# Clock-holding matmuls in the gaps of a self-attention's start, written to the free half of the output bank

## The chip, the cores and the metric

The kernel runs on one Trainium2 chip as one program on eight cores, each with its own part of the data. The metric is the device time of one execution in microseconds, taken on the slowest of the eight cores. A core has a matrix engine (TensorE, in the rows PE; its weight loads are PEld), a vector engine (DVE), a scalar engine (ACT), GpSimd (POOL) and a queue engine (SP). The matrix engine's clock is granted at one of two levels, 2.4 GHz (written 1.00) or 1.2 GHz (0.50).

## The reference

Eight layers are applied to x of shape (2, 1024, 256): four attentions, each followed by a feed-forward part. The change touches the second of them only, a self-attention with 32 heads of 8 features:

```python
xn = (x - mu) / jnp.sqrt(var + 1e-05) * ln_g + ln_b
q = (xn @ wq).reshape(B, S, H, hd)          # H = 32, hd = 8
k = (xn @ wk).reshape(B, S, H, hd)
v = (xn @ wv).reshape(B, S, H, hd)
att = jnp.einsum('bqhd,bkhd->bhqk', q, k) / np.float32(np.sqrt(hd))
p = jax.nn.softmax(att, axis=-1)
o = jnp.einsum('bhqk,bkhd->bqhd', p, v).reshape(B, S, D) @ wo + x
```

## The kernel before, in words

Each core owns 256 of a batch's 1024 rows as queries; keys and values are made of all 1024. The program is cut into regions; region "s" holds this self-attention, its output product and a small expert network (L967 is its first product). Within a region each engine runs a list of instructions written out by hand, and engines meet through semaphores only.

The function `self_attention` works in 8 groups of 4 heads and in 8 steps a group, 64 steps in all. A **step** is four score matmuls (L1461 before the change) into PSUM banks 0 to 3, one exponential of 1024 elements on ACT (L1512), and, two steps later, four matmuls of exponentials by values (`values`, L1447) into columns 0 to 255 of bank 4. Beside the steps run **misc jobs** in banks 5 to 7, in turn. A job of kind **unit** (L1374) computes scores of one head once more with queries on the partitions, and DVE takes their maximum over 512 keys (L1561); 16 units make a group. DVE then folds the maxima (L1565, L1569), a **turn** (L1378) transposes them, and DVE adds them to the queries (L1573), so that the exponentials cannot overflow. A **back** (L1382) transposes a group's output. A job waits until DVE has freed its bank, three jobs back (`misc_free`). Two units go with each step, and they run 20 ahead.

The preparation ahead of the steps makes keys and queries, splits them into rounded parts, and then issues the jobs of `misc_steps[0]`: units 0 to 17, turn 0, units 18 and 19, 21 jobs in all. Behind each second one, up to the sixteenth, stands the value product of 128 keys (`values_of`, L1423). The last five jobs (units 16 and 17, the turn, units 18 and 19) have nothing beside them. Step 0 then waits for the turned maxima (`qm_ready`).

Bank 4 has 512 columns. The outputs use columns 0 to 255, which DVE zeroes in the preparation (the third count of `vector_set`); columns 256 to 511 are not used.

`hold_clock` issues matmuls of constants whose result nobody reads, 128 by 128 each, into a bank that is free. It is called at twelve or so other places, mostly where a normalisation leaves the matrix engine idle. Each such matmul is two rows in the trace, as all matmuls of plain float32 are.

Of the kernel before, what the change touches and what calls it, by code (L numbers as in the profile page):

```python
# [22 lines left out]
P = 128  # L23
# [3 lines left out]
TB = S // PARTS  # L27
# [19 lines left out]
NKC = S // P  # L47
# [107 lines left out]
    return TB if width == TA else P  # L155


def hold_clock(pe, m, count, bank):


    for _ in range(count):
        pe.matmul(m.ps[:, bank, 0:P], m.mean_w[:, :], m.ones[:, 0:P], start=True, stop=True)  # L162


def layer_norm(r, m, name, src, dst, width, src_ready, gain=None, shift=None, linear_of=None, plus=None, plus_ready=always, plus_gain=None,
# [43 lines left out]
    def tensor(pe):  # L209
        if linear_of:  # L210
            operand, operand_ready, weight, _ = linear_of
            w = weight.get(pe) if isinstance(weight, Part) else m.weight(pe, *weight)
            for c in chunks:
                operand_ready(pe, (c + 1) * CW)
                if c >= 2:
                    pe.wait_ge(ready, per * (c - 1))
                for j in range(KD):
                    for k in range(KD):
                        mm = pe.matmul(m.ps[:, 4 + KD * (c % 2) + j, 0:CW], w[:, k, j * P:(j + 1) * P], operand[:, k, at(c)],  # L219
                                       start=k == 0, stop=k == KD - 1)  # L220
                mm.then_inc(projected, 1)
            if width == TB:
                hold_clock(pe, m, 3, 3)

        for c in chunks:
            pe.wait_ge(halved, c + 1)
            pe.matmul(m.ps[:, c, 0:CW], m.mean_w[:, :], sq[:, c, 0, :], start=True, stop=True).then_inc(mean, 1)
        if meanwhile:
            meanwhile(pe)
        elif width == TB:  # L230
            hold_clock(pe, m, 3, 3)

        for c in chunks:
            pe.wait_ge(folded, c + 1)
            pe.matmul(m.ps[:, c, 0:CW], m.mean_w[:, :], sq[:, c, 0, :], start=True, stop=True).then_inc(var, 1)  # L235
        if width == TB:
            hold_clock(pe, m, 4, 3)
# [994 lines left out]
def self_attention(r, m, src, dst, room):  # L1232
# [65 lines left out]
    def bank(job):  # L1298
        return 5 + at_job[job] % MISC

    def unit(U):

        un = U % UNITS
        return U // UNITS, un // (2 * UNITS // HG) * 2 + un % 2, un // 4 % NQ, un // 2 % 2

    def of_step(step):

        within = step % NKC
        return step // NKC, (within % 2 * 2, within % 2 * 2 + 1), (within // 2 * 2, within // 2 * 2 + 1)

    def of_head(j):
        return slice(ROWS * j, ROWS * (j + 1))
# [41 lines left out]
    def tensor(pe):  # L1354
        wk, wq, wv = (m.weight(pe, "s", f"w{w}") for w in "kqv")

        def do(job):
            what, n = job
            at = at_job[job]
            to = m.ps[:, bank(job)]  # L1360
            if at >= MISC:
                pe.wait_ge(misc_free, at - MISC + 1)
            if what == "unit":
                g, j, i, half = unit(n)
                if n == 0:
                    pe.wait_ge(q_taken, 1)
                elif n % UNITS == 0:
                    pe.wait_ge(q_in[trip_of[g]], 16)
                if n == 0:
                    pe.wait_ge(keys_low, 1)  # L1370
                    pe.wait_ge(keys_high, 1)
                elif n % UNITS == 0:
                    pe.wait_ge(k_in[fetch_of[g]], 16)
                mm = pe.matmul(to, qg[of_head(j), g, i * P:(i + 1) * P], kk[of_head(j), g, half * BANK:(half + 1) * BANK], start=True, stop=True)  # L1374
            if what == "turn":
                pe.wait_ge(max_ready, n + 1)
                for i in range(NQ):
                    mm = pe.transpose(to[:, i * P:(i + 1) * P], mt[:, n % 2, i, :], m.ident[:, :])  # L1378
            if what == "back":
                pe.wait_ge(o_evac, n + 1)  # L1380
                for i in range(NQ):
                    mm = pe.transpose(to[:, i * P:(i + 1) * P], o[:, n % 2, i * P:(i + 1) * P], m.ident[:, :])  # L1382
            mm.then_inc(misc_full, 1)
# [29 lines left out]
        def values_of(kc):  # L1413

            if kc < 2:
                pe.wait_ge(k_low, 2 + kc + 1)
            elif kc < 4:
                pe.wait_ge(keys_low, 1)
                pe.wait_ge(keys_high, 1)
            else:  # L1420
                pe.wait_ge(v_evac, kc - 3)
            for k in range(KD):
                mm = pe.matmul(m.ps[:, kc % 4, 0:D], src[:, k, kc * P:(kc + 1) * P], wv[:, k, :], start=k == 0, stop=k == KD - 1)  # L1423
            mm.then_inc(v_full, 1)
# [8 lines left out]
        for n, job in enumerate(misc_steps[0]):  # L1433
            do(job)
            if n % 2 == 1 and n // 2 < NKC:
                values_of(n // 2)

        def values(step):
            g, kc = step // NKC, step % NKC
            pe.wait_ge(exp_done, 2 * (step // 2) + 2)  # L1440
            if kc == 0:
                if g == 0:
                    pe.wait_ge(vector_set, 3)
                else:
                    pe.wait_ge(o_evac, g)
            for j in range(HG):
                mm = pe.matmul(m.ps[ROWS * j:ROWS * j + COLS, 4, 0:TB], vg[:, kc, g * HG + j, :], pr[:, step // 2 % 2, kc % 2, j, :],  # L1447
                               start=kc == 0, stop=kc == NKC - 1)
            mm.then_inc(pv, 1)

        pe.wait_ge(v_evac, NKC)
        for step in range(STEPS):
            g, heads, keys = of_step(step)
            if step % NKC == 0:
                pe.wait_ge(qm_ready, g + 1)
            if step >= 2:
                pe.wait_ge(exp_done, step - 1)

            for part, kc in enumerate(keys):
                for row, j in enumerate(heads):  # L1460
                    mm = pe.matmul(m.ps[:, 2 * (step % 2) + row, part * TB:(part + 1) * TB], kk[of_head(j), g, kc * P:(kc + 1) * P],  # L1461
                                   qm[of_head(j), g % 2, :], start=True, stop=True)
            mm.then_inc(s_full, 1)
            for job in misc_steps[1 + step]:
                do(job)
            if step >= 2:
                values(step - 2)
        values(STEPS - 2)
# [57 lines left out]
    def vector(dve):  # L1526
# [28 lines left out]
        for n, job in enumerate(misc):  # L1555
# [20 lines left out]
            if what == "back":  # L1576
# [6 lines left out]
                dve.sem_inc(misc_free, 1)  # L1583

    part = Part(lambda eng, end: eng.wait_ge(attended, 1), sync, tensor, vector, scalar, gpsimd)

    part.room = pr[:, 0].rearrange("p a h q -> p (a h q)")
# [316 lines left out]
```

## Time and profile before

| | us |
|---|---|
| median of 3 runs | 684.05 (683.19 to 685.95) |
| the profiled execution | 684.11 |
| its span on the slowest core (core 6) | 682.3 |
| spans of the eight cores | 676.9 to 682.3 |
| PE busy on core 6 | 600.5 (88%) |
| DVE busy on core 6 | 460.2 (67%) |
| ACT busy on core 6 | 331.9 (49%) |

The times and the rows come from one profiled execution, and a span runs from a core's first to its last instruction. A matmul's row includes about 0.17 us after its last column has gone in, so rows overlap and a busy share of PE is not its throughput. "Granted clock" in a table of stretches is the mean level over the stretch.

### The profile page before, as it was taken

What the parts mean: (1) busy time and instruction counts of PE and PEld (TensorE: products, weight loads), DVE (VectorE), ACT (ScalarE), POOL (GpSimd) and SP (SyncE); (2) the same over time, 40 slices, a digit from 0 to 9 for tenths busy, and PEclk for the clock granted to TensorE, in tenths of its full rate; (3) what the DMA queues carried; (4) which work ended last, traced back from release to release, by engine and by line L of the source; (5) the groups of instructions that cost most, each with busy time, mean ns of one, the idle gap of its engine ahead of it and who ended that gap; (6) DMA issues with size and microseconds to landing.
All of it is one profiled execution on the core that took longest, in us unless ns stands there. A gap on an engine that the chain in (4) does not pass through costs nothing. (4 is left out here: it accounts for less than half of the span.)

```text
span 682.3 us, 12127 instructions; the slowest of 8 cores (676.9 to 682.3 us)
## 1 busy us (share of the span) xinstructions
PE 600.5 (88%) x4684; PEld 479.7 (70%) x4684; DVE 460.2 (67%) x892; ACT 331.9 (49%) x646; POOL 233.4 (34%) x199
## 2 busy tenths in 40 slices
PE   6958987997799999998948799999598899998985
PEld 4636767994454444447736799999478899997774
DVE  3395657777668799950485866767856776766557
ACT  3235533334623577785305556663136666653351
POOL 3280050005510000000350569892803689850011
PEclk9879997998897699998969799999799899999997
DMA  8913000000057200000753066464230266530000
GB/s 246 276 53 125 2 0 1 1 1 1 1 160 270 104 1 2 1 2 1 238 145 124 1 194 217 147 233 138 78 124 2 82 229 210 163 124 1 1 1 15
DMA packets 43823, 63.39 MB, mean 93 GB/s; under 512 B 7699, under 2 KB 36214, under 8 KB 43446
## 3 DMA queue, kind: packets, MB, share of 16 engines
q1 hardware_dynamic: 43766, 62.62, 28.3%
q8 instruction: 37, 0.61, 0.4%
q14 instruction: 20, 0.16, 0.1%
HBM read 58.87 MB, written 5.05 MB: 94 GB/s over the span
## 5 line engine op out<-in xcount | busy, mean ns | idle before, releaser
L865 POOL TENSOR_TENSOR f_w1l<-raw,f_w1h 128x512 fp32r<-128x512 f32 x56 | 70.8, 1295 | 77.8 <-ACT f_w1h L837 77.7
L909 DVE CAST f_hh<-ps 128x256 fp32r<-128x256 f32 x128 | 53.9, 421 | 49.8 <-ACT ps L853 48.9
L1561 DVE TENSOR_REDUCE self_mp<-ps 128x1 f32<-128x512 f32 x128 | 81.1, 684 | 8.9 <-PE ps L1374 6.6
L771 PE MATMUL ps<-f_hh,f_w2h 128*128 128x256 f32 x256 | 74.5, 291 | 8.2 <-DVE f_hl L911 8.2
L1512 ACT ACTIVATE self_pr<-ps 128x1024 f32<-128x1024 f32 x64 | 65.3, 1024 | 30.5 <-PE ps L1461 30.5
L853 ACT ACTIVATE ps<-ps,vec_sb 128x256 f32<-128x256 f32 x96 | 43.0, 448 | 66.5 <-PE ps L773 66.4
L871 POOL TENSOR_TENSOR f_w2l<-raw,f_w2h 128x512 fp32r<-128x512 f32 x56 | 71.0, 1296 | 9.5 <-ACT f_w2h L841 9.5
L771 PE MATMUL ps<-f_xh,f_w1h 128*128 128x256 f32 x256 | 73.6, 287 | 0.1
L772 PE MATMUL ps<-f_xl,f_w1h 128*128 128x256 f32 x256 | 73.3, 286 | 0.0
L773 PE MATMUL ps<-f_xh,f_w1l 128*128 128x256 f32 x256 | 73.3, 286 | 0.0
L772 PE MATMUL ps<-f_hl,f_w2h 128*128 128x256 f32 x256 | 73.3, 286 | 0.0
L773 PE MATMUL ps<-f_hh,f_w2l 128*128 128x256 f32 x256 | 73.3, 286 | 0.0
L911 DVE TENSOR_TENSOR f_hl<-ps,f_hh 128x256 fp32r<-128x256 f32 x128 | 54.3, 424 | 4.4
L771 PEld LDWEIGHTS ps<-f_hh,f_w2h 128*128 128x128 f32 x256 | 49.9, 195 | 10.0 <-DVE f_hl L911 9.7
L771 PEld LDWEIGHTS ps<-f_xh,f_w1h 128*128 128x128 f32 x256 | 50.0, 195 | 0.2 <-DVE f_xl L880 0.2
L773 PEld LDWEIGHTS ps<-f_xh,f_w1l 128*128 128x128 f32 x256 | 50.0, 195 | 0.0
L772 PEld LDWEIGHTS ps<-f_xl,f_w1h 128*128 128x128 f32 x256 | 50.0, 195 | 0.0
L772 PEld LDWEIGHTS ps<-f_hl,f_w2h 128*128 128x128 f32 x256 | 50.0, 195 | 0.0
L773 PEld LDWEIGHTS ps<-f_hh,f_w2l 128*128 128x128 f32 x256 | 50.0, 195 | 0.0
L608 POOL MEMSET xb_val<- 77x512 f32 x1 | 0.5, 521 | 142.4 <-POOLq L96 142.4
L1447 PE MATMUL ps<-self_pr,self_vg 128*16 128x256 f32 x512 | 43.7, 417 | 1.2 <-ACT self_pr L1512 0.6
L853 ACT ACTIVATE ps<-ps 128x256 f32<-128x256 f32 x64 | 23.5, 367 | 40.9 <-PE ps L773 40.7
(341 smaller groups left out, 1402.9 us busy)
## 6 DMA issues: line engine op xcount, KB each, us to landing
raw<-in_f_w SPq DMA_DIRECT2D x38, 1024.0 KB, 8.2
raw<-in_fa_w SPq DMA_DIRECT2D x2, 1024.0 KB, 10.5
self_kk<-self_keys SPq DMA_DIRECT2D x1, 2048.0 KB, 10.7
f_gate<-gates SPq DMA_DIRECT2D x2, 1024.0 KB, 7.2
bias_table<-bias_by_offset SPq DMA_DIRECT2D x2, 616.0 KB, 7.1
x_all<-in_xT SPq DMA_DIRECT2D x2, 512.0 KB, 6.4
square_a_sb<-in_square_a SPq DMA_DIRECT2D x1, 1024.0 KB, 10.5
square_slots<-in_square_s SPq DMA_DIRECT2D x1, 1024.0 KB, 15.1
```

Source lines behind the costliest of these rows:

```text
L608: pool.memset(val[:, :, :], 0.0).then_inc(val_set, 1)
L771: pe.matmul(out, st_h, mv_h, start=first, stop=False)
L772: pe.matmul(out, st_h, mv_l, start=False, stop=False)
L773: return pe.matmul(out, st_l, mv_h, start=False, stop=last)
L853: act.activation(hidden, hidden, func, bias=bias).then_inc(h_raw, 1)
L865: pool.tensor_tensor(piece1(w1l[:, e % slots], q), piece1(raw1(e), q), piece1(w1h[:, e % slots], q).bitcast(F32), ALU.subtract).then_inc(w ...
L871: pool.tensor_tensor(piece2(w2l[:, e % slots], q), piece2(raw2(e), q), piece2(w2h[:, e % slots], q).bitcast(F32), ALU.subtract).then_inc(w ...
L909: dve.tensor_copy(hh[:, f % RING, :], hidden).then_inc(h_high, 1)
L911: dve.tensor_tensor(hl[:, f % RING, :], hidden, hh[:, f % RING, :].bitcast(F32), ALU.subtract).then_inc(h_split, 1)
L1447: mm = pe.matmul(m.ps[ROWS * j:ROWS * j + COLS, 4, 0:TB], vg[:, kc, g * HG + j, :], pr[:, step // 2 % 2, kc % 2, j, :], start=kc == 0, sto ...
L1512: act.activation(pr[:, step // 2 % 2, :, heads[0]:heads[0] + 2, :].rearrange("p k h q -> p h k q"), m.ps[:, 2 * (step % 2):2 * (step % 2) ...
L1561: dve.tensor_reduce(mp[:, g % 2, i, j, half:half + 1], source, AX, ALU.max).then_inc(misc_free, 1)
```

## The change

`hold_clock` gets a parameter for the first column. In the preparation, after each of the five jobs that have no value product beside them, two such matmuls are issued, into columns 256 to 383 of bank 4, behind a wait for the third count of `vector_set`. In steps 0 and 1, three are issued behind the step's units. From step 2 on, where the first values go into bank 4, nothing is added. Nothing else is moved.

```diff
-def hold_clock(pe, m, count, bank):
+def hold_clock(pe, m, count, bank, column=0):
 
     for _ in range(count):
-        pe.matmul(m.ps[:, bank, 0:P], m.mean_w[:, :], m.ones[:, 0:P], start=True, stop=True)
+        pe.matmul(m.ps[:, bank, column:column + P], m.mean_w[:, :], m.ones[:, 0:P], start=True, stop=True)
...
             do(job)
             if n % 2 == 1 and n // 2 < NKC:
                 values_of(n // 2)
+            elif n >= 2 * NKC:
+                pe.wait_ge(vector_set, 3)
+                hold_clock(pe, m, 2, 4, TB)
...
             for job in misc_steps[1 + step]:
                 do(job)
+            if step < 2:
+                hold_clock(pe, m, 3, 4, TB)
             if step >= 2:
                 values(step - 2)
```

On TensorE, from the last value product (L1423) to the scores of step 0 (L1461), this stands before the change: units are L1374, the turn is L1378.

```order
L1423 MATMUL ps<-square_slots,u 128x256
L1374 MATMUL ps<-self_kk,self_qg 128x512 [waits self_k_in0,self_q_in0,self_misc_free]
L1374 MATMUL ps<-self_kk,self_qg 128x512 [waits self_misc_free]
L1378 MATMUL ps<-ident_sb,self_mt 128x128 [waits self_max_ready,self_misc_free]
L1378 MATMUL ps<-ident_sb,self_mt 128x128
L1374 MATMUL ps<-self_kk,self_qg 128x512 [waits self_misc_free] x2
L1461 MATMUL ps<-self_qm,self_kk 128x256 [waits self_qm_ready,self_v_evac]
```

The same place after the change, from the turn on; L162 is the matmul of `hold_clock`, and the scores are now L1464.

```order
L1378 MATMUL ps<-ident_sb,self_mt 128x128 [waits self_max_ready,self_misc_free]
L1378 MATMUL ps<-ident_sb,self_mt 128x128
L162 MATMUL ps<-ones,mean_w 128x128 [waits self_vector_set]
L162 MATMUL ps<-ones,mean_w 128x128
L1374 MATMUL ps<-self_kk,self_qg 128x512 [waits self_misc_free]
L162 MATMUL ps<-ones,mean_w 128x128 [waits self_vector_set]
L162 MATMUL ps<-ones,mean_w 128x128
L1374 MATMUL ps<-self_kk,self_qg 128x512 [waits self_misc_free]
L162 MATMUL ps<-ones,mean_w 128x128 [waits self_vector_set]
L162 MATMUL ps<-ones,mean_w 128x128
L1464 MATMUL ps<-self_qm,self_kk 128x256 [waits self_qm_ready,self_v_evac]
```

Six matmuls now stand between the turn and the scores of step 0; four more stand ahead of the turn. In steps 0 and 1 on TensorE, after the change:

```order
L1374 MATMUL ps<-self_kk,self_qg 128x512 [waits self_misc_free] x2
L162 MATMUL ps<-ones,mean_w 128x128 x3
L1464 MATMUL ps<-self_qm,self_kk 128x256 x4
L1374 MATMUL ps<-self_kk,self_qg 128x512 [waits self_misc_free] x2
L162 MATMUL ps<-ones,mean_w 128x128 x3
L1464 MATMUL ps<-self_qm,self_kk 128x256 [waits self_exp]
```

The units keep their order; three matmuls stand between a step's units and the next step's scores.

## Rows read from the trace of the kernel before

**Rows 1.** The page of core 6: busy us and share of the span.

```profile
PE 600.5 (88%) x4684; PEld 479.7 (70%) x4684; DVE 460.2 (67%) x892; ACT 331.9 (49%) x646; POOL 233.4 (34%) x199
```

**Rows 2.** The list of cores: span and mean granted clock.

```profile
core 1: 678.0 us, clock 0.926
...
core 4: 682.1 us, clock 0.919
core 5: 680.7 us, clock 0.932
core 6: 682.3 us, clock 0.930
core 7: 679.7 us, clock 0.924
```

**Rows 3.** Stretches of core 6: length, busy (count) of each engine, granted clock, DMA.

```profile
200.00:210.80 10.80, 10.71 (x44) 6.11 (x43) 9.51 (x16) 2.57 (x7) 0.00 (x0) 1.00 0.69 247
210.80:213.10 2.30, 1.73 (x7) 0.68 (x6) 2.13 (x6) 0.38 (x1) 0.00 (x0) 1.00 1.02 410
...
214.40:226.80 12.40, 12.31 (x76) 5.26 (x76) 9.11 (x17) 6.34 (x7) 0.00 (x0) 0.50 0.62 216
226.80:234.80 8.00, 8.00 (x58) 2.95 (x56) 5.22 (x9) 4.41 (x5) 0.00 (x0) 0.50 0.01 2
...
240.80:252.30 11.50, 11.49 (x118) 5.15 (x117) 10.99 (x22) 8.43 (x9) 0.00 (x0) 1.00 0.01 1
313.40:316.60 3.20, 2.78 (x14) 2.49 (x12) 1.16 (x4) 0.60 (x1) 0.00 (x0) 0.50 0.00 0
```

**Rows 4.** Timeline of PE, core 6, the gap: start, length, instructions, idle before.

```profile
210.74 0.51 PE L1374 MATMUL ps<-self_kk,self_qg 32*128 32x512 f32 x2
211.63 0.41 PE L1378 MATMUL ps<-ident_sb,self_mt 128*128 128x128 f32 x2 [0.39 <-DVE self_mt L1569]
212.12 1.09 PE L1374 MATMUL ps<-self_kk,self_qg 32*128 32x512 f32 x2
213.14 0.50 PE L1461 MATMUL ps<-self_qm,self_kk 32*128 32x256 f32 x4
```

**Rows 5.** Timeline of PE, core 6: the turns of groups 1 to 3.

```profile
226.82 0.69 PE L1378 MATMUL ps<-ident_sb,self_mt 128*128 128x128 f32 x2
240.76 0.44 PE L1378 MATMUL ps<-ident_sb,self_mt 128*128 128x128 f32 x2
252.30 0.44 PE L1378 MATMUL ps<-ident_sb,self_mt 128*128 128x128 f32 x2
```

**Rows 6.** Timeline of PE, core 4: the turns of groups 1 to 3.

```profile
225.38 0.69 PE L1378 MATMUL ps<-ident_sb,self_mt 128*128 128x128 f32 x2
242.74 0.69 PE L1378 MATMUL ps<-ident_sb,self_mt 128*128 128x128 f32 x2
256.71 0.44 PE L1378 MATMUL ps<-ident_sb,self_mt 128*128 128x128 f32 x2
```

**Rows 7.** Timeline of PE, core 5, a normalisation: eight clock-holding matmuls.

```profile
99.89 1.95 PE L162 MATMUL ps<-ones,mean_w 128*128 128x128 f32 x16
```

**Rows 8.** Stretch of core 5 right behind them, columns as in rows 3.

```profile
101.80:103.20 1.40, 0.03 (x1) 0.00 (x0) 1.40 (x1) 0.53 (x1) 1.40 (x1) 1.00 0.00 0
```

**Rows 9.** Timeline of DVE, core 6, the gap.

```profile
211.39 1.28 DVE L1561 TENSOR_REDUCE self_mp<-ps 128x1 f32<-128x512 f32 x2
```

**Rows 10.** Groups by line, DVE, core 6, 240.8 to 252.3: busy, mean ns, idle.

```profile
L1561 DVE TENSOR_REDUCE self_mp<-ps 128x1 f32<-128x512 f32 x17 | 10.8, 684 | 0.4
```

**Rows 11.** Timeline of PE: the tail on core 6, then on core 1.

```profile
308.79 1.06 PE L1447 MATMUL ps<-self_pr,self_vg 128*16 128x256 f32 x16 [0.56 <-ACT self_pr L1512]
316.66 0.60 PE L967 MATMUL ps<-n,raw 128*128 128x128 f32 x3 [0.47 <-DVE n L403]
309.34 1.06 PE L1447 MATMUL ps<-self_pr,self_vg 128*16 128x256 f32 x16 [0.57 <-ACT self_pr L1512]
315.89 0.35 PE L967 MATMUL ps<-n,raw 128*128 128x128 f32 x1 [0.48 <-DVE n L403]
```

## The prediction

> **What bounds the kernel now.** I read the page first: PE is busy for 88% of the span, DVE for 67% [rows 1]. Busy PE is not the whole story here, because the granted clock of TensorE has two levels, 1.00 (2.4 GHz) and 0.50 (1.2 GHz). Next the list of cores: core 6 ends last at 682.3 us, core 4 at 682.1, and cores 1, 4 and 7 have a lower mean clock (0.926, 0.919, 0.924) than the others (0.930 and more) [rows 2]. Then the table of stretches through the self-attention: on core 6 the clock is 1.00 in the preparation and in the gap (200.0 to 213.1), and 0.50 from 214.4 to 234.8 [rows 3]. The same table of the other cores shows all eight falling between 209 and 214 us; five come back some 20 us later, as core 6, and cores 1, 4 and 7 some 37 us later, as core 4. That is the difference in mean clock above.
>
> What the slow clock costs is read from the distance between two "turn" transposes (L1378), which stand once in every group of eight steps. On core 6 they start at 211.63, 226.82, 240.76 and 252.30 [rows 4, 5]: 15.2 us wholly slow, 13.9 partly slow, 11.5 at full clock. The later groups repeat the 11.5. On core 4 the starts are 225.38, 242.74 and 256.71 [rows 6], so 17.4 and 14.0; the turn's own row shows the level too, 0.69 us at half clock and 0.44 at full. In a full-clock group DVE is busy 10.99 of 11.50 us, in the slow stretch 9.11 of 12.40 [rows 3]: at full clock the loop is bound by DVE's maxima, at half clock by PE. So extra PE work in a full-clock group costs little, and the clock is worth 3.7 us a group or more.
>
> What PE did before the clock fell: in the gap of core 6 it ran two score units, waited 0.39 us for DVE's fold, ran the two transposes, two more units, and then the scores of step 0 [rows 4]. In 210.8 to 213.1 it was busy 1.73 of 2.30 us with 7 matmuls, against 10.71 of 10.80 us with 44 ahead of it [rows 3].
>
> **The change, part by part.**
>
> *Ten matmuls in the gap.* After each of the five jobs behind the last value product stand two matmuls of 128 columns, each of them two rows in the trace. Sixteen such rows in a row take 1.95 us [rows 7], so 0.12 us a row and 0.24 a matmul: 2.4 us of PE work. Would they hold the clock? The nearest row: on core 5 these same matmuls are nearly all that PE does from 99.9 to 103.2 (1.90 us of them, then 0.03 of 1.40), and the clock stays at 1.00 throughout [rows 7, 8]. The gap would be denser than that: 1.73 us of busy time plus 2.4 us in a stretch that grows by about 1.3. So I expect the clock to hold on all cores.
>
> What lies on the path: the four after the two units before the turn (0.96 us) go where PE waited 0.39 us for DVE anyway; they put the transposes back by about 0.5 us, but DVE is then busy with two maxima until 212.67 (211.39 plus 1.28) and takes the turn's result only behind them [rows 9], so this is hidden. The six behind the turn and the two units (1.46 us, of which nothing lies in a wait) put back the scores of step 0, and with them unit 20, which PE issues after them. Before, that unit's maximum could start when DVE was through with the two before it, at 213.14 plus 2 x 0.63 = 214.4 (0.63 us a maximum at full clock: 10.8 us for 17 [rows 10]). Before, the unit stood right behind the scores of 213.14, which take 0.50 [rows 4], and was done sooner than that, near 214.0. Now it is done at about 214.0 + 1.46 = 215.5, and up to 215.9 with the reloading of weights between unlike matmuls (my estimate for the six changes of weights). DVE starves for some 1.3 us, once.
>
> *Six matmuls in steps 0 and 1.* 3 x 0.24 = 0.73 us each. They stand behind the units of their step, and DVE has two maxima of 0.63 to do meanwhile, so they are hidden, if the clock is up. In steps from 2 on nothing is added; at full clock the loop holds by itself, since core 6 stays at 1.00 in 240.8 to 252.3 without any [rows 3].
>
> *The wait.* Each pair in the gap waits for the zeroing of the output bank, which DVE does in the preparation, ahead of the first maxima. It costs nothing but the pause in loading weights that I put into the 1.3. Queued behind it are the units and scores that only PE issues.
>
> Bounds of the holds' cost: from below 0 (all within waits); from above all 32 rows on the path, 3.9 us. I take 1.3, the starvation above.
>
> *What the clock gives.* Group 0 at full clock without the holds: from 213.14 DVE has 14 maxima and the fold (0.35) before turn 1, 14 x 0.63 + 0.35 = 9.2, so turn 1 at about 222.4 instead of 226.82, a gain of 4.4, less 1.3 for the holds: 3.1. Group 1: 13.9 to 11.5, 2.4. From then on core 6 is as before. On core 4 it is 3.1 + 5.9 + 2.4 = 11.4, so this core ends near 670.7 and drops out of the race.
>
> *The tail.* Behind the last step comes a chain of short work. On core 6 the clock falls there again (the last row of [rows 3]), and from the last value matmuls to the first expert matmul (L967) it takes 316.66 - 308.79 = 7.9 us; on core 1, which keeps its clock, 315.89 - 309.34 = 6.55 [rows 11]. The five cores with the short slow stretch all show the longer tail, the other three the shorter. Core 6 arrives 5.5 us earlier now, at another moment, which is about as likely to be any as the same; the three cores that kept the clock suggest that most moments are harmless. I take off 1.3 (bounds 0 and 1.3).
>
> The sum for core 6: 3.1 + 2.4 + 1.3 = 6.8. Core 5 (680.7), next of those with the same pattern, comes to about 674, so core 6 remains last. The profiled execution took 684.11 us around a span of 682.3, and the median of three runs is 684.05, so the sum applies to either: 684.1 - 6.8 = 677.3.
>
> The Trainium skill has a rule that speaks against counting on more. "TensorE: Matmul & The Clock Gate", section "What's actually happening" (Part 1), says that for modelling, the penalty of the clock's ramp is under 1% of a typical kernel's span. By it no more than 6.8 us is to be had and 677.3 would be the floor; by the rows core 4 alone has 11.4 us in one stretch, so the trace of this core disagrees, and the floor of my range is set by rows.
>
> **The rivals.**
>
> A. *Held, but given back later.* Other places further on (the ends of layers) also fall to 0.50 on some cores and not on others, and the cores' spans differ by several us (678.0 and 682.3, though core 1 loses more here than core 6) [rows 2]. A shift of 5 us may put a fall where there was none. For it: the tail above, where the clock falls on some cores only. Against it: the slowest core has the short slow stretch and still ends last, so it loses much elsewhere already. If a core near the end loses as much again as one slow group costs, 3.7, the time is 681.0.
>
> B. *The clock falls all the same*, a little later, when the ten are too few or stand too early. For it: the gap before had 75% busy PE and still lost the clock, so busy time in the rows is a poor guide. Against it: core 5's row with far less [rows 8]. Then nothing is won and the starvation is paid: 684.1 + 1.3 = 685.4.
>
> C. *Slower: it falls all the same, and comes back a group later.* The return happens in the second group or in the third; on core 6 it was the second (234.8), on core 4 the third. If the holds shift core 6 so that it returns in its third, groups 1 and 2 take 17.4 and 14.0 instead of 13.9 and 11.5: 6.0 more, with the 1.3: 691.4. The point from which it decides is whether core 6's clock is still 0.50 when it reaches turn 2. For it: three cores of eight already do that. Against it: it needs B first.
>
> **How the numbers follow.** Forecast 0.81 at 677.3, its own range 674.0 (no cost of the holds, 1.3 less, and two of the last cores lucky) to 680.2 (holds at twice my cost and the tail not gained: 677.3 + 1.3 + 1.3, and a little for other cores). A 0.08 at 681.0, B 0.07 at 685.4, C 0.04 at 691.4. The range of 8 in 10 is 674.0 to 681.2. About 0.5% (3.4 us) is what a measurement of this kernel can tell from no change: faster than 680.6 is the forecast, 0.81; within 0.5% are A and B, 0.15; slower C, 0.04.
>
> **What the profile after would show.** Right: granted clock 1.00 on every core from 205 to about 300; turns 11.5 us apart from the second on and about 12.1 between the first two; one idle stretch of DVE of about 1.3 us behind the turn; 16 x 2 more rows of L162; the last value matmuls of core 6 at 304.3, of core 4 near 303. Wrong: any core at 0.50 in its first group (B), turns of 17 us (C), or the turns as forecast and the end less than 4 us earlier, which is A.

## The result and the profile after

The changed kernel takes 677.96 us (median of four runs, 675.93 to 678.32), the kernel before 684.05 (median of three, 683.19 to 685.95; a fourth run took 702.27). The ratio of the two is 0.990, with a 95% interval of 0.9865 to 0.9935: faster by 1.0%, and clear of the 0.5% that can be told from no change. The forecast was 677.3 with a range of 674.0 to 681.2. The profiled execution took 677.95 us. (In some executions of any kernel here, as in that of 702.27 us and in many of the later comparisons, the cores of one half of the chip get less clock and take some per cent longer; the ratios leave these out, and the experiments are told by stretches of their profiles.)

The list of cores after the change, span and mean granted clock, against [rows 2]:

```profile
core 0: 669.7 us, clock 0.951
core 1: 676.2 us, clock 0.944
...
core 4: 673.8 us, clock 0.946
...
core 6: 673.7 us, clock 0.944
```

Every core's mean clock has risen, from 0.919 to 0.932 before to 0.944 to 0.954, and the slowest core is now core 1. Core 4 lost 8.3 us, core 6 8.6, and core 1, on which the clock came back late before, only 1.8.

The stretches of core 6 after the change, with the columns of [rows 3]:

```profile
200.00:209.00 9.00, 9.00 (x38) 5.19 (x37) 7.71 (x13) 2.32 (x6) 0.00 (x0) 1.00 0.82 261
209.00:213.90 4.90, 4.90 (x27) 3.46 (x26) 3.58 (x8) 0.39 (x1) 0.00 (x0) 1.00 0.73 284
213.90:223.20 9.30, 9.30 (x100) 5.25 (x99) 8.55 (x16) 7.15 (x7) 0.00 (x0) 1.00 0.74 258
223.20:234.70 11.50, 11.50 (x118) 5.17 (x116) 10.99 (x22) 8.45 (x9) 0.00 (x0) 1.00 0.06 22
```

The reader sees that the clock is 1.00 in every one, where [rows 3] have 0.50 from 214.4 to 234.8. All eight cores show the same up to the end of the steps. PE is busy throughout the gap (4.90 of 4.90 us) where it was busy 1.73 of 2.30. In the first whole group, 223.2 to 234.7, DVE is busy 10.99 of 11.50 us, to the digit what the full-clock group of before showed.

The timeline of PE in the gap, core 6 after (start, length, instructions); the rows answer to [rows 4]:

```profile
208.99 0.50 PE L1374 MATMUL ps<-self_kk,self_qg 32*128 32x512 f32 x1
209.41 0.71 PE L162 MATMUL ps<-ones,mean_w 128*128 128x128 f32 x4
210.05 0.49 PE L1374 MATMUL ps<-self_kk,self_qg 32*128 32x512 f32 x1
210.47 0.71 PE L162 MATMUL ps<-ones,mean_w 128*128 128x128 f32 x4
211.02 0.38 PE L1378 MATMUL ps<-ident_sb,self_mt 128*128 128x128 f32 x2
211.24 0.61 PE L162 MATMUL ps<-ones,mean_w 128*128 128x128 f32 x4
211.78 0.49 PE L1374 MATMUL ps<-self_kk,self_qg 32*128 32x512 f32 x1
212.21 0.71 PE L162 MATMUL ps<-ones,mean_w 128*128 128x128 f32 x4
212.85 0.50 PE L1374 MATMUL ps<-self_kk,self_qg 32*128 32x512 f32 x1
213.28 0.71 PE L162 MATMUL ps<-ones,mean_w 128*128 128x128 f32 x4
213.92 0.50 PE L1464 MATMUL ps<-self_qm,self_kk 32*128 32x256 f32 x4
```

And what DVE does beside it:

```profile
210.58 0.69 DVE L1566 TENSOR_REDUCE self_mp<-ps 128x1 f32<-128x512 f32 x1 [0.26 <-PE ps L1374]
211.44 0.42 DVE L1578 TENSOR_TENSOR self_qm<-ps,self_qg 128x256 fp32r<-128x256 f32 x1 [0.17 <-PE ps L1378]
212.31 0.69 DVE L1566 TENSOR_REDUCE self_mp<-ps 128x1 f32<-128x512 f32 x1 [0.45 <-PE ps L1374]
213.38 0.69 DVE L1566 TENSOR_REDUCE self_mp<-ps 128x1 f32<-128x512 f32 x1 [0.38 <-PE ps L1374]
214.68 5.74 DVE L1566 TENSOR_REDUCE self_mp<-ps 128x1 f32<-128x512 f32 x9 [0.60 <-PE ps L1374]
```

DVE waits five times, 0.26 + 0.17 + 0.45 + 0.38 + 0.60 = 1.86 us, each time for PE. The holds are not only before the scores; each pair stands between DVE and its next unit.

The turns of groups 1 and 2 on core 6 after, against [rows 5]:

```profile
223.18 0.44 PE L1378 MATMUL ps<-ident_sb,self_mt 128*128 128x128 f32 x2
234.73 0.44 PE L1378 MATMUL ps<-ident_sb,self_mt 128*128 128x128 f32 x2
```

From 211.02 the distances are 12.2 and 11.5 us, where they were 15.2 and 13.9. The row of the turn itself reads 0.44 us, its length at full clock.

Four stretches show where the time came from. The numbers come from the start and end times of the rows named, averaged over the eight cores, but for the second line, which has a range:

| stretch | before | after |
|---|---|---|
| start of the region to the last value product (L1390 to L1423) | 24.6 | 23.5 |
| last value product to last output matmul | 98.6 to 99.0 on five cores, 104.9 on three | 94.8 on eight |
| the tail, to the first expert matmul (L967) | 6.4 | 5.7 |
| from there to the end | 363.5 | 364.0 |

The second row is the change's: 3.8 to 4.3 us on five cores and 10.1 or 10.2 on three. The first is not: it lies ahead of the changed place. It is 23.3 us on a core whose clock does not fall at the region's start and 24.7 on one where it does, seven cores of the latter kind before and one after in these two profiles; a later profile of the changed kernel has six of them again, so it comes with the run.

### The profile page after: what moved, and what is told of

Its sections match the earlier page's. It is cut to its first block and busy times, and to the rows that moved or that the text cites. A ratio compares the mean times of both kernels' runs of the same rounds, so it can differ in the third digit from the quotient of the medians.

```text
span 676.2 us, 12191 instructions; the slowest of 8 cores (669.7 to 676.2 us)
## 1 busy us (share of the span) xinstructions
PE 600.5 (89%) x4716; PEld 486.1 (72%) x4716; DVE 452.9 (67%) x892; ACT 333.0 (49%) x646; POOL 234.4 (35%) x199
## 5 line engine op out<-in xcount | busy, mean ns | idle before, releaser
L243 POOL TENSOR_TENSOR sq_a<-n_all 128x256 f32<-128x256 f32 x12 | 9.5, 794 | 96.8 <-DVE n_all L892 49.6
```

The lines of the kernel that those rows point to most:

```text
L243: eng.tensor_tensor(sq[:, c, 0, :], src[:, 0, at(c)], src[:, 1, at(c)], ALU.add).then_inc(halved, 1)
```

## The experiments

Two theories stood at the start. Theory 1: all of the gain is the clock held, and the ten matmuls of the gap cost something on the path. Its rivals said of each part that it is not needed, or that it costs nothing. In the measurements "the stretch" is from the last value product to the last output matmul; it is the same to 0.1 us on all cores of a profile that keep their clock, which whole times are not.

### The gap's ten alone

```diff
-            if step < 2:
-                hold_clock(pe, m, 3, 4, TB)
```

> The ten matmuls of the gap alone, the six of steps 0 and 1 left out. Theory 1 (the gap is what let the clock fall; the six hang on nothing): the granted clock stays 1.00 to about 300 us on all eight cores, the first two turns are 12.1 apart, last value product to last output matmul 94.3 to 94.8 us as after the change, time 677 to 678.5. Rival (the six are needed, since the first steps have no value matmuls yet): some cores fall to 0.50 in steps 0 to 4, turns 15 and 14 or 17 apart there, 99 to 105 us for that stretch, time 682 to 685.

Measured: on cores 1, 4, 5 and 6 the clock held, with a stretch of 94.6 us; on cores 0, 2, 3 and 7 it fell, at 217.7 to 221.5 us, and stayed down for 24 us on two (stretch 102.6) and 55 us on two (112.8). The spans run from 669.4 to 693.5 us. The long ones come from this place: behind the tail, the four cores take 358.7 to 365.6 us and the other four 361.0 to 365.1. Core 3, stretches as in [rows 3]:

```profile
212.00:217.00 5.00, 5.00 (x31) 3.54 (x30) 3.68 (x8) 0.38 (x1) 0.00 (x0) 1.00 0.70 272
217.00:221.40 4.40, 3.73 (x37) 2.00 (x40) 3.78 (x8) 3.08 (x4) 0.00 (x0) 1.00 0.41 96
221.60:270.00 48.40, 48.40 (x330) 19.10 (x324) 32.23 (x59) 24.00 (x26) 0.00 (x0) 0.50 0.12 45
```

The gap is filled and the clock is up through it; the thin place is now the first steps, 217.0 to 221.4, where PE is busy 3.73 of 4.40. So the rival is right here: the six are needed to hold every core. (This rests on one profile. Three of the four cores that fell are neighbours, 0, 2 and 3, but core 7 fell too, beside cores 4 to 6 that held.) And by the cores that held, they cost 94.8 - 94.6 = 0.2 us together.

### The steps' six alone

```diff
-            elif n >= 2 * NKC:
-                pe.wait_ge(vector_set, 3)
-                hold_clock(pe, m, 2, 4, TB)
...
             if step < 2:
+                if step == 0:
+                    pe.wait_ge(vector_set, 3)
                 hold_clock(pe, m, 3, 4, TB)
```

> The six matmuls of steps 0 and 1 alone, none in the gap. Theory 1: the clock falls at the gap on all or most cores as before the change (turns 15 and 14 to 17 apart), time 683 to 686. Rival (it is the thin first steps that let it fall): clock 1.00 throughout, first score no later than before the change, last value product to last output matmul about 92.5 us, time 675 to 676.5.

Measured: the clock fell on all eight cores between 208.6 and 216.1 us, as theory 1 says, but came back sooner on four: after 3.4 us on core 4, 6.8 on cores 1, 2 and 7, 27.3 on the other four. The stretches are 94.2, 95.4 to 95.7 and 102.5. The profiled execution took 682.25 us, a little better than the range I gave. Core 6, then core 4:

```profile
208.00:211.10 3.10, 2.46 (x12) 1.10 (x12) 2.89 (x8) 0.65 (x2) 0.00 (x0) 1.00 0.98 382
211.30:238.40 27.10, 27.10 (x179) 12.27 (x178) 17.59 (x32) 13.07 (x14) 0.00 (x0) 0.50 0.30 102
...
214.50:217.70 3.20, 3.20 (x21) 2.51 (x19) 2.16 (x4) 1.02 (x1) 0.00 (x0) 0.50 0.36 89
217.90:230.00 12.10, 12.09 (x132) 5.60 (x132) 11.45 (x21) 9.41 (x10) 0.00 (x0) 1.00 0.51 189
```

The gap is a cause by itself. The steps' holds do not keep the clock through it. On four cores it came back sooner than on any core of the kernel before; that the holds brought it back is not shown.

### Twice the holds in the gap

```diff
-                hold_clock(pe, m, 2, 4, TB)
+                hold_clock(pe, m, 4, 4, TB)
```

> Four matmuls behind each of the five jobs of the gap instead of two (twenty in all), the six of the steps kept. Theory 1 with its cost: ten more matmuls of 0.22 to 0.24 us all on the path, first score 7.0 to 7.3 us behind the last value product, last value product to last output matmul 97.0 to 97.2 instead of 94.8. Rival (hidden by the vector engine's pace): no more than 95.3. Clock 1.00 by both.

Measured: clock 1.00 on all cores in the steps, first scores 7.1 us behind the last value product, stretch 97.0 us on all eight. Ten more matmuls cost 2.2 us, 0.22 each, so their whole time is on the path. DVE's waits grow with them; in this timeline of core 6 they are the brackets, 0.73 to 1.05 us in place of 0.17 to 0.60:

```profile
212.49 0.69 DVE L1566 TENSOR_REDUCE self_mp<-ps 128x1 f32<-128x512 f32 x1 [0.73 <-PE ps L1374]
213.80 0.42 DVE L1578 TENSOR_TENSOR self_qm<-ps,self_qg 128x256 fp32r<-128x256 f32 x1 [0.62 <-PE ps L1378]
215.12 0.69 DVE L1566 TENSOR_REDUCE self_mp<-ps 128x1 f32<-128x512 f32 x1 [0.90 <-PE ps L1374]
...
218.38 1.29 DVE L1566 TENSOR_REDUCE self_mp<-ps 128x1 f32<-128x512 f32 x2 [1.05 <-PE ps L1374]
```

### Three in the waits

```diff
-            elif n >= 2 * NKC:
+            elif n in (2 * NKC + 1, 2 * NKC + 3):
                 pe.wait_ge(vector_set, 3)
-                hold_clock(pe, m, 2, 4, TB)
+                hold_clock(pe, m, 2 if n == 2 * NKC + 1 else 1, 4, TB)
```

> Three matmuls of the gap instead of ten, only where the matrix engine waits for the vector engine: two behind unit 17 (ahead of the turn), one behind the turned maxima's first unit (19th job), none elsewhere; the six of steps 0 and 1 stay. Theory 1 with its cost (the ten put back the turn by 1.1 us and the scores of step 0 by 1.4 more, and both reach the end): clock 1.00, first score 2.7 to 3.2 us behind the last value product instead of 4.8, last value product to last output matmul 93.0 to 93.3, time 1.5 to 2 us below the changed kernel, about 676. Rival A (the cost is hidden, since the vector engine sets the pace): the stretch stays at 94.8. Rival B (three are too few): cores fall to 0.50, 99 us or more, 684.

Measured: on the six cores that held, the first scores come 2.3 us behind the last value product, as with no holds and sooner than the 2.7 to 3.2 expected, and the stretch is 92.7 to 92.8 us. Their spans are 666.8 to 671.9. But on cores 2 and 5 the clock fell (at 212.3 and 212.7), the stretch is 102.5 and the spans 683.9 and 684.3, and the slowest core sets the time: 686.05 us in the profiled execution, not 676. So theory 1 is right on the cost, and rival B on the clock. The ten cost 94.8 - 92.7 = 2.1 us, and fewer cost nothing where they fill waits; but three do not hold every core. The instructions do not decide which core falls: cores 0 (which held) and 2 (which fell) ran the same ones, from 209.1 and 208.9 us on. These two are also the plainest evidence for what the clock is worth, 102.5 against 92.8 us for one program in one execution. The changed kernel itself was profiled at other times; beside this run, ten holds kept the clock through the gap on all eight cores (first experiment), and so did twenty. This is core 2's table:

```profile
209.00:212.20 3.20, 3.12 (x18) 1.96 (x18) 2.99 (x8) 0.69 (x2) 0.00 (x0) 1.00 1.01 392
212.40:239.50 27.10, 27.10 (x179) 12.39 (x178) 17.64 (x32) 13.18 (x14) 0.00 (x0) 0.50 0.28 100
```

PE's rows are busy 3.12 of 3.20 us in a stretch at whose end the clock falls. So a high share of busy rows does not tell that the clock will hold.

### One wait instead of five

```diff
             elif n >= 2 * NKC:
-                pe.wait_ge(vector_set, 3)
+                if n == 2 * NKC:
+                    pe.wait_ge(vector_set, 3)
                 hold_clock(pe, m, 2, 4, TB)
```

> The changed kernel with the wait for the zeroed bank once, before the first pair of holds, instead of before each of the five. If part of the 2.1 us that the ten cost is the pause in loading weights at each wait: first score 0.3 to 0.5 us sooner than 4.9 us behind the last value product, last value product to last output matmul 94.3 to 94.5 us. Rival (it is the matmuls' own time, 0.22 us each, since ten more cost 2.2): 4.9 and 94.8 as before.

Measured: first scores at 4.9 us and a stretch of 94.7 to 94.8 us, as the changed kernel. Four of the five waits gone change nothing, so they cost nothing; the matmuls' own time is the cost.

### Holds spread over the waits

```diff
-            elif n >= 2 * NKC:
+            elif n in (2 * NKC + 1, 2 * NKC + 3):
                 pe.wait_ge(vector_set, 3)
-                hold_clock(pe, m, 2, 4, TB)
+                hold_clock(pe, m, 4 if n == 2 * NKC + 1 else 1, 4, TB)
...
-            for job in misc_steps[1 + step]:
+            for z, job in enumerate(misc_steps[1 + step]):
                 do(job)
+                if step == 0 and z == 0:
+                    hold_clock(pe, m, 2, 4, TB)
             if step < 2:
                 hold_clock(pe, m, 3, 4, TB)
```

> Holds only where the matrix engine waits for the vector engine, but more of them than in the run with three: four behind unit 17, one behind the unit after the turn, two between the two units of step 0, and the three behind the units of steps 0 and 1 (thirteen in all, the changed kernel has sixteen). If the cost is that of holds on the path: stretch from the last value product to the last output matmul 92.7 to 93.0 us on every core that keeps its clock, and clock kept on all eight, so 1.8 to 2.1 us below the changed kernel, about 675.5 to 676.5. Rival (what keeps the clock is dense work right at the gap, and seven spread thin are too few): one or more cores at 0.50 from 212 on, 102 us there.

Measured: clock 1.00 on all eight cores, stretch 93.4 to 93.5 us. That is 1.3 us less than the changed kernel's, short of the 1.8 to 2.1 expected. Against the cores that held with three, 0.7 us are left: the turn comes 1.35 us behind the last value product instead of 0.91, which is 0.4, and from it to the next turn it is 11.5 us instead of 11.2, the other 0.3. The ratio to the kernel before is 0.988 (0.9832 to 0.9928); the profiled execution took 677.56 us, above the 675.5 to 676.5 expected.

### The same with holds in the tail

```diff
         values(STEPS - 1)
+        hold_clock(pe, m, 2, 1)
         for job in misc_steps[-1]:
             do(job)
+        hold_clock(pe, m, 2, 1)
...
         mm.then_inc(t_full, 1)
+        hold_clock(pe, m, 3, 1)
```

> The kernel with spread holds plus seven in the attention's tail (two behind the last values, two behind the last back, three behind the output's transposes; free bank 1), all where the matrix engine waits. If the longer tail of some cores (6.5 to 7.1 us instead of 5.5, with the clock at 0.50 for a few us) is the clock's: tail 5.5 to 5.7 on all eight cores; in the time 0 to 1 us below the kernel with spread holds, since only the cores that fell there win, and further on all is drawn anew. Rival (the holds delay the tail's short chain): tail 5.9 or more on all.

Measured: the tail is 5.5 us on all eight cores. It was 5.5 on all eight in the run before this one too, so the holds are hidden, but that they keep the clock is not shown: there was no fall to prevent. That the longer tail is the clock's is shown by all ten profiles together: 5.5 us on the 53 cores whose clock stays up in the tail, 6.5 to 7.7 on the 27 where it falls. The timeline of core 6 here and of core 1 of the changed kernel, where the clock falls in the tail:

```profile
303.14 0.71 PE L162 MATMUL ps<-ones,mean_w 128*128 128x128 f32 x4
303.81 0.41 PE L1382 MATMUL ps<-ident_sb,self_o 128*128 128x128 f32 x2
304.06 0.61 PE L162 MATMUL ps<-ones,mean_w 128*128 128x128 f32 x4
304.78 0.66 PE L1485 MATMUL ps<-ident_sb,n 128*128 128x128 f32 x4
305.27 0.83 PE L162 MATMUL ps<-ones,mean_w 128*128 128x128 f32 x6
306.21 2.02 PE L384 MATMUL ps<-t,square_slots 128*128 128x128 f32 x16
```

```profile
302.41 0.41 PE L1382 MATMUL ps<-ident_sb,self_o 128*128 128x128 f32 x2 [0.59 <-ACT self_o L1510]
303.38 0.66 PE L1481 MATMUL ps<-ident_sb,n 128*128 128x128 f32 x4 [0.56 <-DVE n L1585]
304.81 3.03 PE L384 MATMUL ps<-t,square_slots 128*128 128x128 f32 x16 [0.78 <-ACT t L1524]
```

L384 takes 2.02 us with the clock up and 3.03 with it down for part of the time, which is the whole difference of 1.0 us between the two tails. The profiled execution took 679.46 us, above the run before this one and not 0 to 1 us below. The ratio to the kernel before is 0.9858 (0.9804 to 0.9911). It is the best value of all kernels run, but its interval covers the others', so that it is faster than the kernel with spread holds isn't shown; the spread holds and the tail's are faster than the kernel before.

### The changed kernel once more

No edit; run beside the last two.

> The changed kernel once more, to be compared with the two before it on the same chip. Stretch from the last value product to the last output matmul 94.8 us and clock 1.00 there on all eight cores; time about 677 to 678 and 0.987 to 0.993 of the kernel before.

Measured: stretch 94.7 to 94.8 on all eight cores, clock 1.00 there, ratio 0.9897 (0.986 to 0.9934). The profiled execution took 680.28 us, above the 677 to 678 expected. The tail was 6.9 us on core 7 and 5.5 on the other seven.

## Why the prediction was right, and where its terms were off

**That the clock holds.** Right, on all eight cores, in all four profiles with ten or more holds in the gap and six in the steps. That it is the clock that pays is shown by cores that ran the same instructions in one execution, some at full clock and two not (three in the waits), and by the price of a slow stretch over five lengths of it. Against the stretch of the same kernel with the clock held (92.7 us without cost on the path, 94.6 for the gap's ten alone), 20.5 us at half clock cost 6.3 us (before, 99.0), 37.5 cost 12.2 (before, 104.9), 27.3 cost 9.8 (three in the waits), 23.9 cost 8.0 and 54.6 cost 18.2 (the ten alone): 0.31 to 0.36 of its length each time. The short falls of the steps' six alone cost more for their length: 3.4 us cost 1.5 and 6.8 cost 2.7 to 3.0, by the same 92.7.

The Trainium skill names in "TensorE: Matmul & The Clock Gate", section "HAM oscillation — how this bites in real kernels", waits of PE between bursts as what brings the clock down. Here the longest wait in the gap was 0.39 us [rows 4] and the clock fell on every core, so the trace of this kernel shows a fall without such a wait.

**The cost of the holds** is the step that missed. I put 1.3 us, as one starvation of DVE behind the scores, and called the four ahead of the turn hidden. The run with three in the waits gives the base, and with it the cost, 2.1 us. Of this 1.1 us lies ahead of the turn, which comes 2.0 us behind the last value product instead of 0.9. I had overlooked that a hold between unit 16 and unit 17 separates two units that ran side by side [rows 4, 0.51 us for both], so DVE gets the second one late and the turn comes late on PE. The run with spread holds has the four together behind unit 17, and there the turn is put back by 0.5 us, as I had reckoned; splitting the two units makes the rest. The 1.3 also held a pause in loading weights at the waits, up to 0.4 us, which came from no row; the run with one wait shows none. DVE starves at five places, not at one. The bounds (0 and 3.9) held the cost.

**Groups 0 and 1.** Forecast 12.1 and 11.5, measured 12.2 and 11.5. The agreement of group 0 is two errors that cancel: without holds it is 11.2, not 10.8 as my count of maxima gave, and the holds behind the turn cost 1.0, not 1.3. The stretch on core 6 was to shrink by 5.5 us and shrank by 4.3; on core 4 by 11.4, and it was 10.2: each 1.2 too much, nearly all of it the turn's delay (0.8 us behind the last value product before, 2.0 after).

**The tail.** On core 6 it was to shrink by 1.3 us, and it did, from 6.8 to 5.5 (counted from the end of the last output matmul, not from the start of its group as in the prediction). That a longer tail is the clock's is borne out. That the fall would be absent at core 6's new moment was a guess that came true; it came on two other cores, 1 and 2, with 6.5 us, and core 1 is the one that ended last.

**The steps' six.** I called them hidden, and they are (0.2 us). I also wrote of the ten that I expected the clock to hold with them; they would not have done so alone, which the first experiment shows.

**The end.** Core 6 was to stay last at 675.5 and ended at 673.7: the stretch gave 1.2 less than forecast, and what came ahead of the change and behind the tail gave 3.0 that no term had. (Next behind core 6 in its pattern was core 0 with 681.1 us, not core 5; it would have come to 674.3, so nothing hung on it.) The last core was core 1, through something of rival A's kind far behind the change. Its table of stretches at the beginning of the last region:

```profile
611.00:615.50 4.50, 3.21 (x27) 2.87 (x25) 3.23 (x9) 0.69 (x2) 0.76 (x4) 1.00 0.02 5
616.30:619.50 3.20, 3.20 (x14) 2.46 (x12) 2.34 (x7) 1.39 (x6) 0.00 (x0) 0.50 0.00 0
```

The clock falls there at 616.2 on this core alone, and from the last expert matmul to the end it takes 64.9 us where the other seven take 61.1 to 61.4. Of these 3.6 us, 1.7 come by the end of this fall; the other 2.0 arise in the last product (L1048), where the clock falls on seven of the eight cores, but 53 us behind the experts on core 1 and 46 to 48 on the six others. Without these 3.6 us core 3 (674.0 us) would have ended last. So the closeness of 677.3 to 677.96 owes something to chance; the mechanism, its place and its sign don't. The first of the two falls speaks for rival A in small: it stands on 10 of the 48 cores in the six profiles where all eight kept their clock in the steps, and on none of the 32 others. Whether it is the earlier arrival that brings it was not tested.

The Trainium skill puts the penalty of the ramp, for modelling, under 1% of a typical span ("TensorE: Matmul & The Clock Gate", section "What's actually happening"). By it no more than 6.8 us were to be had. The profiled execution became shorter by 6.2 us, but the three cores with 104.9 us had paid 12.2, 1.8% of their span, in this one stretch, so their rows do not agree with it.

**Open.** Why the last part varies between 359 and 369 us from core to core is not traced to its falls one by one, beyond the two above.

## What to carry to other kernels

Look for a fall of the granted clock at a thin place, and price it by the loop behind it and not by the place: a gap of 2.3 us cost 6 to 12 us, since the loop ran at half clock until it came up again. Put holds where the matrix engine waits for another engine, not between two matmuls that another engine is waiting for: there each cost its full 0.22 us. Judge the number of holds by all eight cores of a profile, since three held six of eight and the slowest sets the time, and look for the next thin place behind the first.

## What the runs showed of the hardware that I had not expected

The clock's return varies from core to core as much as its fall, with the same instructions. In the loop at half clock, PE's rows are busy all the time (27.10 of 27.10 us on core 2 of the run with three), and still the return took 20.5 us or more in 18 of the 22 falls at this place: 20.5, 23.9, 27.3, 37.5 or 54.6. The four short ones, 3.4 and 6.8 us, were all in the kernel that has holds in the first steps and none in the gap. So this loop keeps the full clock, as every group after a return shows, but was slow to get it back. That holds in the first steps bring it back sooner is what the four short ones suggest; it wasn't tested by itself, four other cores of that kernel took 27.3 us, and so did the two cores that fell with three holds in the waits and the same six in the steps.
